# A graph attention layer: the masks of edges of one node from a comparison in place of matrix products, a pause of the scatters loosened, and the weighting of values moved ahead of the adds

**Trace summary.** One profiled execution on the slowest core, in us unless ns is written; L12 is line 12 of the kernel. 1 busy time (PEld: TensorE's weight loads), 2 busy tenths in 40 slices (PEclk: granted clock), 3 DMA queues, 4 the chain that ended last, 5 costly groups with the idle time before them and its releaser, 6 DMA issues. The chain is left out here.

```text
span 2615.5 us, 58442 instructions
## 1 busy us (share of the span) xinstructions
PE 1849.8 (71%) x14649; PEld 1499.2 (57%) x14650; DVE 1625.3 (62%) x4834; ACT 1620.8 (62%) x3682; POOL 1774.7 (68%) x1799
## 2 busy tenths in 40 slices
PE   4657777677776777766177778888888888887315
PEld 4645555555555555555156666776666666666214
DVE  6534544444455444554068788788788887887756
ACT  8976677766777767775146656656656566565204
POOL 2006777777777777777677777777777777777355
PEclk9998888888888888888566777777888888876655
DMA  4023333333333333331144444444444444446303
GB/s 190 0 68 86 89 100 97 92 88 88 100 97 93 88 88 99 94 96 42 43 107 110 109 109 108 110 109 109 108 111 109 109 109 110 110 109 93 69 18 96
DMA packets 161592, 245.56 MB, mean 94 GB/s; under 512 B 44655, under 2 KB 104989, under 8 KB 161275
## 3 DMA queue, kind: packets, MB, share of 16 engines
q0 software_dynamic: 70528, 133.75, 20.8%
q1 hardware_dynamic: 84502, 107.97, 14.6%
q10 hardware_dynamic: 6509, 3.20, 0.4%
HBM read 216.08 MB, written 28.70 MB: 94 GB/s over the span
## 5 line engine op out<-in xcount | busy, mean ns | idle before, releaser
L1078 POOL DMA_INDIRECT attend_kv<-kv_rows,attend_rec x880 | 862.1, 980 | 281.5 <-issue 267.8
L682 POOL DMA_INDIRECT sorted_records<-rank_record,rank_row x832 | 804.0, 966 | 314.8 <-issue 247.6
L1139 PE MATMUL attend_sum_ps<-attend_wv,attend_hot 128*128 128x136 f32 x1760 | 384.4, 403 | 89.0 <-ACT attend_piece L1245 45.5
L1139 PEld LDWEIGHTS attend_sum_ps<-attend_wv,attend_hot 128*128 128x128 f32 x1760 | 360.8, 302 | 102.8 <-issue 102.6
L1107 PE MATMUL attend_q_ps<-q,attend_hot_t 128*128 x2640 | 355.7, 245 | 71.8 <-DVE attend_prod L1294 62.3
L870 DVE TENSOR_TENSOR rank_before<-rank_same_ps,below 128x512 bf16<-128x512 f32 x208 | 134.0, 686 | 373.0 <-PE rank_same_ps L728 373.0
L1107 PEld LDWEIGHTS attend_q_ps<-q,attend_hot_t 128*128 128x128 bf16 x2640 | 255.5, 100 | 169.2 <-issue 97.0
L1294 DVE TENSOR_TENSOR attend_prod<-attend_q_ps,attend_kv 128x512 f32<-128x512 f32 x220 | 142.2, 688 | 234.1 <-DMA attend_kv<-kv_rows,attend_rec 234.1
L1222 ACT CAST attend_hot<-attend_hot_b 128x1024 f32<-128x1024 bf16 x110 | 222.4, 2022 | 95.1 <-DVE attend_hot_b L1351 86.9
L771 PE MATMUL rank_project_ps<-w_kvq,rank_x_t 128*128 128x256 f32 x100 | 61.1, 715 | 289.4 <-ACT rank_x_t L826 289.4
L800 ACT ACTIVATE rank_off<-iota_r,neg_lo 128x128 bf16<-128x128 bf16 x832 | 254.8, 394 | 13.9 <-DVE rank_record L947 13.8
(11 more groups left out here) (273 smaller groups left out, 4179.9 us busy)
## 6 DMA issues: line engine op xcount, KB each, us to landing
rank_edges<-in_edge_attr SPq DMA_DIRECT2D x103, 512.0 KB
rank_lo_rows<-lo_by_tile SPq DMA_DIRECT2D x104, 256.0 KB, 3.6
attend_kv<-kv_rows,attend_rec POOLq DMA_INDIRECT x880
sorted_records<-rank_record,rank_row POOLq DMA_INDIRECT x832, 2.1
sorted_records<-prepare_blank POOLq DMA_DIRECT2D x8, 888.0 KB, 11.1
attend_rec<-sorted_records SPq DMA_DIRECT2D x110, 64.0 KB
merge_rows<-prepare_zero POOLq DMA_DIRECT2D x2, 1800.0 KB, 23.4
kv_rows<-rank_kv_out SPq DMA_DIRECT2D x49, 64.0 KB
```

Of the source, the lines that this page charges most:

```text
L682: pool.indirect_dma_start(rec_dram[:, :], bass.IndirectOffsetOnAxis(ap=row[:, v, t:t + 1], axis=0), record[:, v, t, :], None).then_inc(sca ...
L1078: pool.indirect_dma_start(kv[:, v, t, :], None, kv_dram[:, :], bass.IndirectOffsetOnAxis(ap=rec[:, v, t, H + 2:H + 3], axis=0)).then_inc(k ...
L1139: mm = pe.matmul(sum_ps[:, bank, i * W:(i + 1) * W], hot[:, u, t, :], wv[:, v % 4, t, :], start=True, stop=True)
```

**Starting point.**

- median of 3 runs: 2614.87 us (2613.41 to 2619.1)
- profiled execution, own time: 2617.2 us
- its span: 2615.5 us
- GpSimd busy: 1774.7 us (68%)
- TensorE busy: 1849.8 us (71%)
- VectorE busy: 1625.3 us (62%)
- ScalarE busy: 1620.8 us (62%)

**Computes.**

```python
q = (x @ q_w.T + q_b).reshape(n, HEADS, HEAD_DIM)
k = (x @ k_w.T + k_b).reshape(n, HEADS, HEAD_DIM)
v = (x @ v_w.T + v_b).reshape(n, HEADS, HEAD_DIM)
row, col = (edge_index[0], edge_index[1])
scores = jnp.einsum('ehd,ehd->eh', q[row], k[col]) / jnp.sqrt(jnp.float32(HEAD_DIM))
scores = scores + edge_emb @ eb_w.T + eb_b
seg_max = jax.ops.segment_max(scores, row, num_segments=n)
exp_scores = jnp.exp(scores - seg_max[row])
seg_sum = jax.ops.segment_sum(exp_scores, row, num_segments=n)
attn = exp_scores / (seg_sum[row] + 1e-10)
weighted_v = attn[..., None] * v[col]
out = jax.ops.segment_sum(weighted_v, row, num_segments=n)
out = out.reshape(n, HIDDEN)
out = out @ out_w.T + out_b
x = _layernorm(x + out, axis=-1)
```

**Modification.** In ranking the mask `before` was the product of the transposed one-hot matrices (`same`, eight matrix products a step) times a triangle `below`, read from PSUM. Now VectorE compares the keys repeated over all partitions (`lo_rows`) with the key of the partition's own edge (`lof`) and multiplies by `below`, in one operation for each of eight tiles. The repeated keys are thus read by VectorE too, and their next load waits for it. `lof` holds the key where `neg_lo` held its negative, and the squares take a scale of -1. The pause of GpSimd's scatters waits for slots one step less far ahead. In attention VectorE's weighting of the values moves ahead of the first six adds of sums.

```diff
--- before.py
+++ after.py
@@ -94,7 +94,7 @@
                 r = {
                     "meta": rsb("meta", [P, CI, 3], I32),
                     "lo": rsb("lo", [P, CI], BF16), "hi": rsb("hi", [P, CI], BF16),
-                    "neg_lo": rsb("neg_lo", [P, CI], F32),
+                    "lof": rsb("lof", [P, CI], F32),
                     "start_a": rsb("start_a", [P, BC], BF16), "start_r": rsb("start_r", [P, BC], BF16),
                 }
                 constants(nc, c, r, acc, src, dst, q_w, q_b, k_w, k_b, v_w, v_b, out_w, out_b, eb_w, eb_b)
@@ -224,7 +224,7 @@
             then(dve.scalar_tensor_tensor(low[:], hif[:], -float(BN), srcf[:], ALU.mult, ALU.add))
             then(dve.tensor_scalar(low[:], low[:], 1.0, None, ALU.add))
             dve.tensor_copy(r["lo"][:], low[:])
-            dve.tensor_scalar(r["neg_lo"][:], low[:], -1.0, None, ALU.mult)
+            dve.tensor_copy(r["lof"][:], low[:])
             dve.tensor_copy(r["meta"][:, :, 1], low[:])
 
             dve.wait_ge(const_done, 7)
@@ -407,7 +407,7 @@
                     act.wait_ge(hot_of_ready, len(theirs) * (k - 1) + i + 1)
                 for t in range(G):
                     ins = act.activation(off2[:, i, t, :], c["iota_r"][:], ACT.Square,
-                                         bias=r["neg_lo"][:, ds((R * k + v) * G + t, 1)])
+                                         bias=r["lof"][:, ds((R * k + v) * G + t, 1)], scale=-1.0)
                 ins.then_inc(squared, 1)
 
             def hot(k, i):
@@ -583,7 +583,6 @@
         project_ps = psum("project_ps", [P, 512], F32)
         edge_ps = psum("edge_ps", [P, 2, 4, P], F32)
         next_ps = psum("next_ps", [P, 512], F32)
-        same_ps = psum("same_ps", [P, 2, 4, P], F32)
         slot_ps = psum("slot_ps", [P, 512], F32)
         bias_ps = psum("bias_ps", [P, 512], F32)
         edges_in = [sem(f"edges_in{u}") for u in range(2)]
@@ -593,8 +592,8 @@
         lo_in = [sem(f"lo_in{v}") for v in range(4)]
         x_in = [sem(f"x_in{i}") for i in range(2)]
         kv_stored = [sem(f"kv_stored{i}") for i in range(2)]
-        hot_ready, squared, squared_t, lo_ready, lo_kept, same_ready, before_ready = map(
-            sem, ("hot_ready", "squared", "squared_t", "lo_ready", "lo_kept", "same_ready", "before_ready"))
+        hot_ready, squared, squared_t, lo_ready, lo_kept, before_ready = map(
+            sem, ("hot_ready", "squared", "squared_t", "lo_ready", "lo_kept", "before_ready"))
         x_turned, x_kept, projected, q_added, q_part0, q_rest, q_part1, q_part2 = map(
             sem, ("x_turned", "x_kept", "projected", "q_added", "q_part0", "q_rest", "q_part1", "q_part2"))
         next_ready, next_a_kept, next_r_kept, slots_ready = map(
@@ -617,6 +616,8 @@
                 if not until(k, v, 4):
                     sp.wait_ge(squared_t, s - 3)
                     sp.sem_inc(c["carrier"], 1)
+                    sp.wait_ge(before_ready, s - 3)
+                    sp.sem_inc(c["carrier"], 1)
                 rows = lo_dram[ds(s * G, G), :].rearrange("(a t) e -> a (t e)", a=1)
                 sp.dma_start(lo_rows[:, v].rearrange("p t e -> p (t e)"), rows.broadcast_to([P, G * P])).then_inc(lo_in[v], 16)
 
@@ -676,8 +677,8 @@
                 pool.wait_ge(meta_kept, s + 1)
                 pool.sem_inc(c["carrier"], 1)
                 for t in range(G):
-                    if t == G // 2 and not until(k, v, 4) and inside(k, v, 3):
-                        pool.wait_ge(slots_ready, s + 3)
+                    if t == G // 2 and not until(k, v, 4) and inside(k, v, 2):
+                        pool.wait_ge(slots_ready, s + 2)
                         pool.sem_inc(c["carrier"], 1)
                     pool.indirect_dma_start(rec_dram[:, :], bass.IndirectOffsetOnAxis(ap=row[:, v, t:t + 1], axis=0),
                                             record[:, v, t, :], None).then_inc(scattered[v], 16)
@@ -717,18 +718,6 @@
                                    start=False, stop=(t == G - 1))
                 mm.then_inc(next_ready, 1)
 
-            def same(k, v):
-
-                s = 4 * k + v
-                pe.wait_ge(lo_kept, s + 1)
-                for q in range(2):
-                    if not until(k, v, 1):
-                        pe.wait_ge(before_ready, 2 * s - 1 + q)
-                    for t in range(4):
-                        mm = pe.matmul(same_ps[:, q, t, :], hot_lo_t[:, v, 4 * q + t, :], hot_lo_t[:, v, 4 * q + t, :],
-                                       start=True, stop=True)
-                    mm.then_inc(same_ready, 1)
-
             def biases(k, v):
 
                 s, u = 4 * k + v, v % 2
@@ -746,7 +735,8 @@
             def slots(k, v):
 
                 s, u = 4 * k + v, v % 2
-                pe.wait_ge(before_ready, 2 * s + 2)
+                pe.wait_ge(before_ready, s + 1)
+                pe.wait_ge(lo_kept, s + 1)
                 pe.wait_ge(next_r_kept, s + 1)
                 if not until(k, v, 1):
                     pe.wait_ge(picked_ready, s)
@@ -773,7 +763,6 @@
 
             def step(k, v):
                 count_up(k, v)
-                same(k, v)
                 if not last(k, v):
                     turn_edges(*ahead(k, v))
                 biases(k, v)
@@ -797,7 +786,7 @@
                 if not until(k, v, 1):
                     act.wait_ge(lo_kept, s)
                 for t in range(G):
-                    ins = act.activation(off2[:, t, :], c["iota_r"][:], ACT.Square, bias=r["neg_lo"][:, ds(s * G + t, 1)])
+                    ins = act.activation(off2[:, t, :], c["iota_r"][:], ACT.Square, bias=r["lof"][:, ds(s * G + t, 1)], scale=-1.0)
                 ins.then_inc(squared, 1)
                 act.wait_ge(lo_in[v], 16 * (k + 1))
                 act.activation(off2_t[:], lo_rows[:, v], ACT.Square, bias=c["neg_row"][:, 0:1]).then_inc(squared_t, 1)
@@ -865,10 +854,13 @@
             def front(k, v):
 
                 s, u = 4 * k + v, v % 2
-                for q in range(2):
-                    dve.wait_ge(same_ready, 2 * s + q + 1)
-                    dve.tensor_tensor(before[:, u, 4 * q:4 * q + 4, :], same_ps[:, q], bcast(c["below"][:], 1, 4),
-                                      ALU.mult).then_inc(before_ready, 1)
+                dve.wait_ge(lo_in[v], 16 * (k + 1))
+                if not until(k, v, 2):
+                    dve.wait_ge(slots_ready, s - 1)
+                for t in range(G):
+                    ins = dve.scalar_tensor_tensor(before[:, u, t, :], lo_rows[:, v, t, :], r["lof"][:, ds(s * G + t, 1)],
+                                                   c["below"][:], ALU.is_equal, ALU.mult)
+                ins.then_inc(before_ready, 1)
                 dve.wait_ge(next_a_kept, s + 1)
                 dve.tensor_tensor(next_r[:, u].rearrange("p t b -> p (t b)"), next_ps[:, 0:(G + 1) * BC],
                                   next_a[:, u].rearrange("p t b -> p (t b)"), ALU.subtract).then_inc(next_r_kept, 1)
@@ -1363,12 +1355,9 @@
                     relative(*ago2)
                 if inside(*ago1):
                     scans(*ago1)
-                for t in range(6):
-                    if adds:
-                        add(bucket, *ago4, t)
                 if inside(*ago2):
                     weigh(*ago2)
-                for t in range(6, G):
+                for t in range(G):
                     if adds:
                         add(bucket, *ago4, t)
                 if own:
```

**Effect.** Change in run time: +3.3%.

The changed kernel takes 2701.51 us (median of 8 runs, 2698.64 to 2703.62) against 2616.41 us before: a ratio of 1.0326, 95% interval 1.0314 to 1.0337. It is 3.3% slower, far outside the range.

What follows compares the result with a forecast made beforehand. The prediction took GpSimd to set the pace in ranking and attention, its work untouched. Only the looser pause counted: 2614.9 - 3 = 2612 us, between 2600 and 2626 us 8 times in 10.

Steps and rivals of the forecast that it cites:

- GpSimd sets the pace in ranking and in attention: Ranking: 548 scatters busy 530.0 us, idle 171.3 us, fill 400 to 1100 us; attention: GpSimd waits only for its own issue.
- TensorE's products are off the path and VectorE has room for the comparisons: Ranking: TensorE loses 0.76 us a step; VectorE's step grows by up to about 1 us, absorbed by 3.6 us idle.
- The weights come sooner in attention beside a GpSimd that never stops, so nothing changes there: Attention: weights come some 1.5 us sooner in a step; nothing given back except some tenths at the drain.
- A one-hot of 1024 columns in bf16 beside a gather that still took 0.95 us: VectorE operation beside a GpSimd gather, cited against the comparisons' SBUF reads slowing GpSimd's scatters.
- The way to a slower kernel that the prediction priced at 26 us: Ranking: eight SBUF-only comparisons slow scatters beside them, 0.25 us a step over 104 steps, giving 2641 us; slower had chance 0.18.
- The looser pause as worth 2 to 3 us, 10 at the very most: Ranking: returns only GpSimd's idle time above the usual gap, 0.013 us x 832 scatters; pause hardly ever waited for.

**Why the prediction was wrong.**

**The main cause.** The changed kernel is slower, 2701.5 us against 2616.4 us, because the weighting now directly follows a scan on VectorE. Both read two tensors in SBUF, and a gather of GpSimd (an indirect DMA that it issues) that starts during the scan stands still until both are over: about 2.2 us where 0.95 is usual. 92 of 880 gathers took over 1.5 us (4 before), and 90 of them start in that scan. GpSimd sets the pace of attention, so its 91.9 us of longer gathers go into the time nearly whole; ranking gives 8.6 us back. With the weighting alone put back behind six adds the kernel took 2603.8 us; with one add between scan and weighting 2609.2 us; with three adds ahead 2689.2 us, because then the weighting and a one-hot each begin just ahead of a gather. The time does not rise with the number of adds that come late; it follows what VectorE does at the moment when a gather starts. Against the kernel with the weighting alone put back, the busy time of the gathers and the median time grow together: by 3.0 and 5.4 us with one add ahead, by 39.3 and 41.4 us with the weighting at its early place but cut into eight operations, by 83.5 and 85.4 us with three adds ahead, and by 94.1 and 97.7 us in the changed kernel. The early weighting alone, in the kernel before, cost 67 us (2689.0 us in one run against 2621.8 us) with 72 long gathers; why the same order holds 92 beside the new ranking is open.

**GpSimd sets the pace in ranking and in attention: right.** It does so after the change too; in attention it waits for nothing but its own issue, 0.30 us a gather. That also excludes TensorE's lower granted clock (0.66 against 0.83 of full speed, both from 1800 to 2300 us) as the cause: a slower TensorE would have to show as a wait of GpSimd's.

**TensorE's products are off the path and VectorE has room for the comparisons: right.** The eight comparisons took 2.19 us a step, within the 1.6 to 2.4 us foreseen, in VectorE's idle time. The changed kernel with the weighting put back gained 0.43%, the looser pause alone in the kernel before 0.41%. The scatters' busy and idle time together is 1109.9 us in the first and 1108.9 us in the second, so whatever the comparisons are worth is less than these runs can tell.

**The weights come sooner in attention beside a GpSimd that never stops, so nothing changes there: the step that failed.** It put the moved weighting at no cost: it took the length of a gather as a constant and asked only who waits for whom. An engine that never waits can still be slowed inside its instructions by another engine's new place in time. The mean of 980 ns beside a usual 950 already showed that some gathers were stretched; the 1.09 us gathers that met the scan and the weighting stood in the timeline around 1805 to 1809 us, and at 1319.70 us, where the weighting followed the scan directly, one of 2.06 us.

**A one-hot of 1024 columns in bf16 beside a gather that still took 0.95 us, as evidence against a conflict of the two engines: misread.** That operation began 0.36 us after the gather did. Where the same operation begins 0.07 us ahead of a gather, as with three adds ahead of the weighting, the gather takes 1.45 us. Two bars that overlap don't show that there is no conflict; it must be looked for where the one that may be blocked starts second. The way to a slower kernel that the prediction priced at 26 us named the right mechanism, VectorE's operations on SBUF slowing GpSimd's DMAs, but for the comparisons in ranking. There the scatters' busy time grew by only 811.3 - 804.0 = 7.3 us, and in attention, where the weighting of 1.2 us moved, it wasn't priced.

**The looser pause as worth 2 to 3 us, 10 at the very most: too small.** It gave 0.41%, about 11 us. The estimate came from 400 to 1100 us, where GpSimd is never idle for more than 0.45 us ahead of a scatter. The two waits that it removes or cuts, 8.78 and 4.45 us, lie at 253 and 267 us, where ranking fills its pipeline; with the looser pause alone 2.74 and 0.54 us are left of them.

The Trainium skill, SBUF — State Buffer, section "Who interferes with whom", says that a VectorE instruction with two SBUF inputs contends with a GpSimd instruction that reads SBUF, that the port pair that they share is an exclusive lock, and that the order of issue decides who is blocked. The trace agrees: the gathers read their indices in SBUF, those that start behind the scan or the weighting wait for it (1.1 to 2.3 us in the changed kernel), and those of the kernel before that start 0.23 us or more ahead of a weighting do not wait for it (0.95 us). The same section reports a probe in which `tensor_tensor` did not stall a DMA; the indirect DMAs here were stalled by it, up to 2.31 us in place of 0.95, and the measurement decides. The section has the pair held for one whole instruction, by which a waiting gather would get its turn between two. Here that came out after the scan with adds behind it, but not between the scan and the long weighting (2.2 us) nor between the eight parts of the cut one (1.36 us, until the last part was over).

**What to carry to other kernels.**

Where GpSimd issues indirect DMAs without a pause, its instructions' mean length is the pace, and VectorE's operations with two SBUF inputs are a cost to it even when VectorE has time to spare: keep the long ones apart, with an operation on PSUM between them, and look at the phase against the start of the gathers before and after a move. One place in the order can be worth 3%, and the neighbouring place nothing. Price waits of a pipeline in its fill and drain as well, not only in a steady stretch.

**What the runs showed of the hardware.**

- A gather that starts while VectorE runs an operation with two inputs in SBUF is held until it is over. It ends 0.82 us after the weighting of 1.2 us or the bf16 one-hot of 0.69 us (0.81 to 0.84 us in all but one of over 900 cases in the eight traces), and 0.76 us after the scan of 0.42 us where adds follow it. A gather alone takes 0.95 us, so by these differences an estimated 0.13 to 0.19 us of it lie ahead of the point at which it is held.
- A gather that got its turn isn't held by what starts later: 98 weightings of the kernel before began 0.23 us or more after a gather, and left each at 0.95 us. The loser can be VectorE: where a gather starts in the first 0.04 us of the scan it keeps its 0.95 us, and the scan takes 0.45 to 0.49 us in place of 0.42; from 0.05 us on the gather is the one that is held.
- An operation with one input in PSUM does not hold a gather: 0.95 us beside products of 0.69 us.
- Eight comparisons of 128 columns in a row, with a pointer scalar each (the key that is compared with, read from a tensor), hardly hold the scatters: those that start among them took 1.01 us in the mean and at most 1.27 us, where 0.96 is usual, although the row lasts 2.19 us. Eight weightings of 128 f32 columns in a row held a gather until the last was over. The runs don't show what makes the difference.
